# Two attention fronts of a four-layer kernel: 128 tokens split off, heads loaded by pairs, minima on three banks, idle products among them

**Trace summary.** One profiled execution on the slowest core, in us unless ns is written; L12 is line 12 of the kernel. 1 busy time (PEld: TensorE's weight loads), 2 busy tenths in 40 slices (PEclk: granted clock), 3 DMA queues, 4 the chain that ended last, 5 costly groups with the idle time before them and its releaser, 6 DMA issues.

```text
span 3266.5 us, 91164 instructions
## 1 busy us (share of the span) xinstructions
PE 2725.6 (83%) x39796; PEld 1432.6 (44%) x39796; DVE 1828.1 (56%) x3413; ACT 1427.1 (44%) x3099; POOL 647.8 (20%) x700
## 2 busy tenths in 40 slices
PE   3478888898878988789887888878988798887887
PEld 1365324742256412664136632365324652256412
DVE  4445665466654666537655366545675456654364
ACT  1244454435444364344734436334454335444262
POOL 0121221312112211212213122121221212112210
PEclk8699988998899988989979999799898999899997
DMA  3211222012220123201331022211222012220111
GB/s 101 62 22 50 44 72 55 15 49 48 76 50 13 49 50 77 55 5 53 66 84 30 13 78 70 54 22 50 42 75 55 15 50 48 75 47 14 49 43 42
DMA packets 243101, 161.00 MB, mean 49 GB/s; under 512 B 178440, under 2 KB 223752, under 8 KB 234256
## 3 DMA queue, kind: packets, MB, share of 16 engines
q1 hardware_dynamic: 226704, 134.19, 16.4%
q10 hardware_dynamic: 16000, 20.98, 2.8%
HBM read 107.85 MB, written 47.50 MB: 48 GB/s over the span
## 4 chain that ended last, share of the span: by engine, by line
PE 67%; DVE 17%; DMA 5%; issue 5%; ACT 3%; SPq 2%; POOL 0%; ACTq 0%; DVEq 0%
PE bank L973 7%; PE bank L679 6%; PE bank L1035 4%; PE bank L961 4%; PE bank L698 4%; PE bank L907 4%; PE bank L571 4%; PE bank L898 3%; PE bank L899 3%; PE bank L635 3%; PE bank L1014 3%; PE bank L1049 2%; PE bank L694 2%; PE bank L665 2%; DMA arenaA<-heads_scratch 2%
## 5 line engine op out<-in xcount | busy, mean ns | idle before, releaser
L1293 ACT ACTIVATE arenaB<-bank,arenaB 128x512 f32<-128x512 f32 x512 | 346.9, 685 | 137.2 <-DVE arenaB L1714 130.7
L1714 DVE TENSOR_REDUCE arenaB<-bank 128x2 f32<-128x1024 f32 x256 | 311.4, 1222 | 152.9 <-PE bank L961 152.9
L1500 DVE TENSOR_TENSOR arenaB<-bank,W 128x256 f32<-128x256 f32 x384 | 159.8, 422 | 341.3 <-PE bank L679 335.6
L679 PE MATMUL bank<-arenaB 64*64 64x64 f32 x6144 | 250.0, 235 | 68.1 <-DVE arenaA L1544 51.2
L1445 DVE SCALAR_TENSOR_TENSOR arenaA<-bank,W,arenaA 128x511 f32<-128x511 f32 (+2 forms) x384 | 286.3, 747 | 22.6 <-ACT arenaA L1130 4.4
L973 PE MATMUL bank<-arenaB 128*1 128x512 f32 x1024 | 271.4, 624 | 22.3 <-DVE arenaB L1719 22.3
L698 PE MATMUL bank<-arenaB 64*64 64x64 f32 x6144 | 247.3, 233 | 33.2 <-DVE arenaB L1500 16.2
L1901 POOL TENSOR_TENSOR arenaB<-arenaB,arenaA 128x512 f32<-128x512 f32 x120 | 152.0, 1272 | 617.5 <-DMA arenaA<-comb_scratch 376.5
L571 PE MATMUL bank<-W 128*128 128x512 f32 x548 | 273.8, 639 | 0.0
L1143 ACT ACTIVATE arenaB<-bank 128x256 f32<-128x256 f32 x384 | 146.8, 385 | 270.7 <-PE bank L698 222.2
L679 PEld LDWEIGHTS bank<-arenaB 64*64 64x64 f32 x6144 | 223.6, 148 | 92.2 <-DVE arenaA L1544 59.0
(11 more groups left out here) (234 smaller groups left out, 5037.9 us busy)
## 6 DMA issues: line engine op xcount, KB each, us to landing
arenaA<-comb_scratch SPq DMA_DIRECT2D x24, 1280.0 KB, 9.2
l_scratch<-arenaB SPq DMA_DIRECT2D x32, 512.0 KB, 2.6
arenaB<-gamma_scratch SPq DMA_DIRECT2D x16, 640.0 KB, 7.9
arenaB<-eg_scratch SPq DMA_DIRECT2D x32, 256.0 KB, 10.0
A<-l_scratch SPq DMA_DIRECT2D x512, 4.0 KB, 1.7
arenaB<-x_scratch SPq DMA_DIRECT2D x512, 4.0 KB
arenaA<-eg_scratch SPq DMA_DIRECT2D x16, 512.0 KB, 7.5
heads_scratch<-arenaB SPq DMA_DIRECT2D x64, 128.0 KB, 2.0
```

What stands on the lines that cost most here:

```text
L679: mm = pe.matmul(cell(bank, res_half(e, g), q), L[c][s, q, :], T[s, q, :], start=True, stop=True)
L1293: ex = sc.activation(Ering[i % 8], ps[PAIR_BANK[p % 3] + t][:, :], ACT.Exp, bias=mcol[:, i % 8:i % 8 + 1], scale=-1.0, accum_out=zcol[:, i ...
L1500: ve.tensor_tensor(Wm[:, 4 * g:4 * g + 4, :], group(bank, g).rearrange("a (q t) -> a q t", q=4), mask, ALU.mult).then_inc(w_ev.sem, 1)
L1714: ve.tensor_reduce(mcol[:, 2 * (p % 4):2 * (p % 4) + 2], both(bank), AX, ALU.min).then_inc(a_m.sem, 1)
```

**Old kernel.**

- time, median of 3: 3280.2 us (3275.74 to 3281.2)
- profiled execution: 3268.35 us, span 3266.5 us
- TensorE matmuls (PE): 2725.6 us busy, 83% of the span
- VectorE (DVE): 1828.1 us, 56%
- ScalarE (ACT): 1427.1 us, 44%
- GpSimd (POOL): 647.8 us, 20%
- mean granted clock of TensorE: 0.907
- chain that ended last: PE 67%, DVE 17%, DMA 5%, issue 5%, ACT 3%

**Computes.**

```python
x = x + _L0_attn_ref(_layernorm(x, axis=-1), ...)   # gated delta rule, 16 heads
x = x + _L0_ffn_ref(_layernorm(x, axis=-1), ...)    # 15 experts, top 3, and a shared one
x = x + _L1_attn_ref(_layernorm(x, axis=-1), ...)
x = x + _L1_ffn_ref(_layernorm(x, axis=-1), ...)

def _L1_attn_ref(X_embed, Wq, bq, Wk, bk, Wv, bv, Wo, bo):
    Q = X_embed @ Wq + bq
    K = X_embed @ Wk + bk
    V = X_embed @ Wv + bv
    Q = Q.reshape(N, heads, L, dh)          # the same for K, V
    Q = Q * scale
    K = K * scale
    scores = jnp.einsum('neax,nebx->neab', Q, K)
    A = jax.nn.softmax(scores, axis=2)
    Out = jnp.einsum('neab,neax->neax', A, V)
    Out = Out.reshape(N, L, H)
    return Out @ Wo + bo

def _L1_ffn_ref(x, router_prob, norm_w, norm_b, q_w, q_b, ...):
    for e in range(e_cnt):                  # e_cnt = 4
        xe = x[:, e * n:(e + 1) * n, :]
        xn = _layernorm(xe, norm_w, norm_b)
        m = d // 2 ** e
        xm = xn[..., :m]
        qs.append(jnp.einsum('bnm,dm->bnd', xm, q_w[:, :m]) + q_b)   # the same for k, v
    ...
    attn = jnp.einsum('bhqd,bhkd->bhqk', q, k) * scale
    attn = jax.nn.softmax(attn, axis=-1)
    attn_out = jnp.einsum('bhqk,bhkd->bhqd', attn, v)
    ...                                     # group e: out = attn_out[:, :m] @ o_w[:m, :m].T + o_b[:m], plus x
```

**Modification.**

- First attention: tokens 0 to 127 are normalised, projected, split, stored and read ahead of the other 384, with signals, scratch and a place on the partitions of their own. The scores of the first 8 pairs need only those 128. The gate's softplus of the next sequence moves on VectorE behind the splits.
- The copies of one part to its places in scratch become one transfer with a broadcast source instead of up to three; the order of the six products of parts is permuted for that.
- Nested attention: the norm's weight and scale are applied in one pass, and the norm's bias enters through twelve products of 128 columns, computed ahead of the projections, which accumulate onto them; the scales are signalled in two halves. The spread is read in four transfers of two heads each. The minima rotate over three banks instead of two; 23 of them instead of 18 stand ahead of the transposed scores. Behind each of the first 23 products stands an idle product of 128 columns.
- Each of the three later layer norms runs a one-column square root first, on ScalarE.

```diff
 PAIR_BANK = (0, 2, 6)
+NEG_BANK = (2, 3, 6)
+FIRST = 128
 NX = 4
...
-Q_PARTS, K_PARTS = (0, 0, 1, 0, 1, 2), (0, 1, 0, 2, 1, 0)
+Q_PARTS, K_PARTS = (0, 0, 0, 1, 1, 2), (1, 0, 2, 0, 1, 0)
+Q_PLACES, K_PLACES = (slice(0, 3), slice(3, 5), slice(5, 6)), (slice(1, 6, 2), slice(0, 5, 4), slice(2, 3))
 BASE = 8
...
-        QXrow, KXrow = (A[:, o:o + 2048].bitcast(BF16) for o in (8192, 10240))
-        QX, KX = (t.rearrange("a (g t) -> a g t", g=16) for t in (QXrow, KXrow))
+        QXrow, KXrow = ([A[x, o:o + 8 * z].bitcast(BF16) for x, o, z in places] for places in
+                        (((slice(0, 48), 8192, FIRST), (slice(64, 112), 8192, S - FIRST)),
+                         ((slice(0, 48), 8192 + 8 * FIRST, FIRST), (slice(64, 112), 8192 + 8 * (S - FIRST), S - FIRST))))
+        QX, KX = ([r.rearrange("a (g t) -> a g t", g=16) for r in t] for t in (QXrow, KXrow))
         QHrow, KHrow = (A[:, o:o + 2048].bitcast(BF16) for o in (12288, 14336))
         QH, KH = (t.rearrange("a (h t) -> a h t", h=8) for t in (QHrow, KHrow))
         Vflat = A[:, 8192:10240]
...
+        head_d = [nc.dram_tensor(f"heads_scratch{h}", [2, 6 * 128, z], BF16, kind="Internal").ap()
+                  for h, z in enumerate((FIRST, S - FIRST))]
         nest_d = nc.dram_tensor("nested_scratch", [2, 6 * 128, S], BF16, kind="Internal").ap()
         max_d = nc.dram_tensor("max_scratch", [32, 128], BF16, kind="Internal").ap()
...
-        def attn_store(eng, b, t, part):
+        def attn_store(eng, b, h, t, part):
 
             if part < 2:
-                eng.wait_ge(a_cast.sem, a_cast.at(b, 2 * part + 2 - t))
+                eng.wait_ge(a_cast.sem, a_cast.at(b, 4 * h + 2 * part + 2 - t))
             else:
-                eng.wait_ge(a_dve.sem, a_dve.at(b, 6 - t))
-            for i in range(6):
-                if (Q_PARTS, K_PARTS)[t][i] == part:
-                    eng.dma_start(head_d[t, :, 128 * i:128 * i + 128, :].rearrange("h r z -> r h z"),
-                                  (qsp, ksp)[t][part].rearrange("r (h z) -> r h z", h=2)).then_inc(a_wr[3 * t + part].sem, 16)
+                eng.wait_ge(a_dve.sem, a_dve.at(b, 6 * h + 6 - t))
+            tok = (slice(0, FIRST), slice(FIRST, S))[h]
+            eng.dma_start(head_d[h][t, :, :].rearrange("(i r) z -> r i z", i=6)[:, (Q_PLACES, K_PLACES)[t][part], :],
+                          (qsp, ksp)[t][part][:, tok].unsqueeze(1).broadcast_to([128, 3 - part, tok.stop - tok.start])
+                          ).then_inc(a_wr[h][3 * t + part].sem, 16)
 
         def nested_store(eng, b, t, part):
 
...
-            for i in range(6):
-                if (Q_PARTS, K_PARTS)[t][i] == part:
-                    eng.dma_start(nest_d[t, 128 * i:128 * i + 128, :], (qsp, ksp)[t][part]).then_inc(b_wr[3 * t + part].sem, 16)
-
-        def attn_reads(eng, b, t):
+            eng.dma_start(nest_d[t, :, :].rearrange("(i r) z -> r i z", i=6)[:, (Q_PLACES, K_PLACES)[t][part], :],
+                          (qsp, ksp)[t][part].unsqueeze(1).broadcast_to([128, 3 - part, S])).then_inc(b_wr[3 * t + part].sem, 16)
+
+        def attn_reads(eng, b, h, t):
 
             eng.wait_ge(f2_mm.sem, f2_mm.at(b, NE))
...
-                eng.dma_start((QXrow, KXrow)[t][64 * h:64 * h + 48, :],
-                              head_d[t, h, :, :].rearrange("(x g) z -> x (g z)", g=16)).then_inc(a_in[t][h].sem, 16)
+                stored = a_wr[h][3 * t + part]
+                eng.wait_ge(stored.sem, stored.at(b, 16))
+            eng.dma_start((QXrow, KXrow)[t][h], head_d[h][t, :, :].rearrange("(x g) z -> x (g z)", g=16)).then_inc(a_in[t][h].sem, 16)
 
         def nested_reads(eng, b, t):
 
             for part in range(3):
                 stored = b_wr[3 * t + part]
                 eng.wait_ge(stored.sem, stored.at(b, stored.per))
-            eng.dma_start((QHrow, KHrow)[t][0:96, :], nest_d[t, :, :].rearrange("(x g) z -> x (g z)", g=8)).then_inc(b_dma.sem, 16)
+            for k in range(4):
+                eng.dma_start((QHrow, KHrow)[t][0:96, 1024 * k:1024 * k + 1024],
+                              nest_d[t, :, :].rearrange("(x g) z -> x (g z)", g=8)[:, 1024 * k:1024 * k + 1024]
+                              ).then_inc(b_heads[k].sem, 16)
 
 
         @block.sync
...
-                attn_store(sp, b, 1, 0)
-                attn_store(sp, b, 0, 0)
-                attn_store(sp, b, 1, 1)
-                attn_reads(sp, b, 0)
+                attn_store(sp, b, 0, 1, 0)
+                attn_store(sp, b, 0, 0, 0)
+                attn_store(sp, b, 0, 1, 1)
+                attn_store(sp, b, 1, 1, 0)
+                attn_store(sp, b, 1, 0, 0)
+                attn_reads(sp, b, 0, 0)
+                attn_store(sp, b, 1, 1, 1)
+                attn_reads(sp, b, 1, 0)
                 if follow:
                     gate_stores(b + 1)
                     last_gammas(b + 1)
@@ -517,6 +529,7 @@
                 nested_store(sp, b, 1, 0)
                 nested_store(sp, b, 0, 0)
                 nested_store(sp, b, 1, 1)
+                nested_store(sp, b, 0, 2)
                 nested_reads(sp, b, 0)
                 for g in range(2):
...
-                mm.then_inc(ln_pe.sem, 1)
+                    mm.then_inc(ln_pe.sem, 1)
 
...
                 layer_norm(b, 2)
+                pe.wait_ge(xn_first.sem, xn_first.at(b, 1))
+                for k, name in enumerate(("wk", "wq")):
+                    pe.matmul(ps[2 + 4 * k][:, 0:FIRST], w(name), xn[:, 0:FIRST], start=True, stop=True).then_inc(a_mm.sem, 1)
                 pe.wait_ge(ln_dve.sem, ln_dve.at(b, 6))
-                for k, name in enumerate(("wk", "wq", "wv")):
-                    pe.matmul(ps[2 + k][:, :], w(name), xn[:, :], start=True, stop=True).then_inc(a_mm.sem, 1)
+                for k, name in enumerate(("wk", "wq")):
+                    pe.matmul(ps[3 + 4 * k][:, 0:S - FIRST], w(name), xn[:, FIRST:S], start=True, stop=True).then_inc(a_mm.sem, 1)
+                pe.matmul(ps[4][:, :], w("wv"), xn[:, :], start=True, stop=True).then_inc(a_mm.sem, 1)
                 keep_warm(12)
                 pe.wait_ge(a_in[0][0].sem, a_in[0][0].at(b, 16))
-                pe.wait_ge(a_dve.sem, a_dve.at(b, 6))
+                pe.wait_ge(a_dve.sem, a_dve.at(b, 12))
                 pe.wait_ge(a_act.sem, a_act.at(b, 1))
                 if follow:
...
                         pe.wait_ge(a_e.sem, a_e.at(b, p - 2))
-                    if p == NP // 2:
+                    if p == FIRST // 16:
                         pe.wait_ge(a_in[0][1].sem, a_in[0][1].at(b, 16))
                     for i in (2 * p, 2 * p + 1):
                         g, k, u = 4 * (i // 16) + i % 4, i // 4 % 4, i // 16 % 2
-                        r0 = 64 * (g // 8)
+                        h, r0 = (0, 0) if g < FIRST // 32 else (1, 64)
+                        z = 32 * g - FIRST * h
                         if k == 0:
                             pe.wait_ge(a_kx.sem, a_kx.at(b, g + 1))
                         mm = pe.matmul(ps[PAIR_BANK[p % 3] + i % 2][:, :],
                                        KXe[u][r0:r0 + 48, 512 * (i % 4) + 128 * k:512 * (i % 4) + 128 * k + 128],
-                                       QX[r0:r0 + 48, :, 32 * (g % 8):32 * (g % 8) + 32], start=True, stop=True)
+                                       QX[h][:, :, z:z + 32], start=True, stop=True)
                     mm.then_inc(a_s.sem, 1)
 
...
+                mean(b, 3)
+                for e in range(NX):
+                    m = D >> e
+                    for k, name in enumerate(("kw", "qw")):
+                        pe.matmul(ps[2 + k][:, 128 * e:128 * e + 128], w(name, p1=m),
+                                  w("nb", p1=m).broadcast_to([m, 128]), start=(e == 0), stop=False)
+                    pe.matmul(ps[4][:, 128 * e:128 * e + 128], w("nb", p1=m).broadcast_to([m, 128]),
+                              w("vw", p1=m), start=(e == 0), stop=False)
+                variance(b, 3)
+                keep_warm(1)
+                spread_scale(b, 3)
                 pe.wait_ge(b_xn.sem, b_xn.at(b, 1))
                 for k, name in enumerate(("kw", "qw")):
                     for e in range(NX):
                         m = D >> e
                         mm = pe.matmul(ps[2 + k][:, 128 * e:128 * e + 128], w(name, p1=m),
-                                       xn[0:m, 128 * e:128 * e + 128], start=True, stop=True)
+                                       xn[0:m, 128 * e:128 * e + 128], start=False, stop=(e == NX - 1))
                     mm.then_inc(b_mm.sem, 1)
                 for e in range(NX):
                     m = D >> e
                     mm = pe.matmul(ps[4][:, 128 * e:128 * e + 128], xn[0:m, 128 * e:128 * e + 128],
-                                   w("vw", p1=m), start=True, stop=True)
+                                   w("vw", p1=m), start=False, stop=(e == NX - 1))
                 mm.then_inc(b_mm.sem, 1)
                 keep_warm(10)
                 if follow:
```

(125 more changed lines are left out.)

10 lines of the change are left out of this document (removed).

**Effect.** Run time went down by 2.9%.

The changed kernel takes 3182.45 us (median of 4, 3176.81 to 3193.16) against 3277.97 us measured beside it, 96 us less: a ratio of 0.9714, 95% interval 0.9686 to 0.9743. The forecast was 3180 us. The profiled execution is the longest of the four, 3193.16 us.

The account below looks back on a forecast made before the run. Per sequence TensorE waits for transfers at two fronts, the first and the nested attention; elsewhere its own work stays. Gains of 14 us less 1.5 give 12.5 us, times 8 sequences 100 of 3280.2: 3180 us, range 3150 to 3224.

Parts of the forecast that it names:

- the first attention's front: Before the first scores: with 128 tokens ahead, the read lands near 1557, idle products bind, ending near 1559; 6.5 us off.
- half a microsecond of slow clock saved: First attention: TensorE no longer idles ahead of the scores, so 0.5 us of slow clock may go too.
- 5 us from an earlier start of the minima: Nested attention: projections and idle products end earlier, spreading by head pairs starts minima at once, 1261.85 to about 1256.5.
- minima at a pace of 0.69 us: Nested attention: the minima keep VectorE's pace of 0.69 us each.
- 1.5 us from fewer minima among the scores: Nested attention: 23 instead of 18 minima precede the scores, in a wait for row maxima, leaving fewer among them; 1.5 us.
- the 0.5 forecast for it: Nested attention: the idle product may lift the clock of 0.58, worth 0.5 us.
- The bias products' delay: Nested attention: bias products delay the variance about 1 us; one affine pass and half the scale spreading give that back.
- colliding transfers: 1.5 us taken off the sum for transfers that collide with the second stores and the gate's broadcasts.
- The strongest way to slower: Clock stays at half, 23 minima at 0.89 us, early reads queue, fronts gain nothing: 3317 us; chance of slower 0.03.

**Why the prediction was right, and which of its steps were not.**

**The main cause: the first attention's front no longer waits for a read.** With the first attention's part of the change put alone into the kernel before, the time falls by 51 us (3217.86 against 3268.97 us), of the 96 us measured for the whole change (83 us when it was run again). From the update of x to the first scores a sequence takes 19.9 us instead of 26.5. The forecast said that the early read would be asked for 12.5 us and land 18 us behind the update, so that the twelve idle products bind and 6.5 us a sequence go. In the trace the read is asked for 12.1 us (1520.17 - 1508.11) and GpSimd copies 17.2 us behind the update, the idle products end at 19.9 us, and 50.5 us / 8 = 6.3 us a sequence went. This step held, with its mechanism and its size. The 384 later tokens were in time as well: GpSimd copies their first keys at 1534.23, 6.3 us behind the first scores at 1527.96, and VectorE takes the eighth pair, the last of the early tokens, 14.5 us behind them.

That part holds more than the split of 128 tokens: stores with a broadcast source, a square root ahead of the norm, the softplus moved. They were not run apart. The trace speaks for the split. The idle products end 19.9 us behind the update where they ended 20.3 us behind it, so the shorter norm is worth 0.4 us of the 6.3. And the other 384 tokens, which are stored in the new way too, but behind the early ones, are copied 26.1 us behind the update, no earlier than all 512 were in the kernel before (1564.95 - 1539.17 = 25.8 us):

```profile
1539.17 0.75 DVE L1681 SCALAR_TENSOR_TENSOR x<-bank,W,x 128x512 f32<-128x512 f32 x1 [2.10 <-PE bank L907]
...
1564.95 4.49 POOL L1908 COPY arenaB<-arenaA 48x512 bf16<-48x512 bf16 x8 [29.11 <-DMA arenaA<-heads_scratch]
```

**Missed: half a microsecond of slow clock saved.** The forecast said that scores which follow the idle products at once spare a slow stretch. The stretch moved. It had begun 1.4 to 3.1 us ahead of the first scores in seven of the eight sequences; in the changed kernel's profile it begins 4.0 to 5.3 us behind them. Windows of 4 us of the changed kernel from its first scores on (stretch, length, busy us by engine, then TensorE's granted clock, DMA share and GB/s):

```profile
1528.00:1532.00 4.00, 2.03 (x9) 0.55 (x8) 3.40 (x3) 2.14 (x7) 0.00 (x0) 1.00 1.02 163
1532.00:1536.00 4.00, 3.79 (x11) 0.42 (x12) 2.65 (x6) 3.90 (x11) 1.77 (x4) 0.66 0.91 112
1536.00:1540.00 4.00, 4.00 (x10) 0.31 (x10) 1.59 (x3) 2.32 (x8) 0.53 (x1) 0.50 0.03 3
1540.00:1544.00 4.00, 4.00 (x11) 0.33 (x8) 2.29 (x4) 1.72 (x5) 1.50 (x3) 0.56 0.12 12
```

TensorE fills the three pairs of banks at full clock and then stands for VectorE's and ScalarE's first tiles, 2.03 us busy in 4; behind that the clock falls from 1.00 to 0.50 and stays there for some 10 us in this sequence, for 3 to 14 in others. The Trainium skill, "TensorE: Matmul & The Clock Gate", Part 1, gives half rate as the state of an idle array; the trace agrees in its direction, though the array was not idle throughout but busy for half of the 4 us. The 32 pairs and their end took 493.1 us over eight sequences before and 494.6 to 504.1 us in six profiles with the early tokens, so 0.2 to 1.4 us a sequence were lost instead of 0.5 won; a profile with the old front took 496.9 us, so the lower end is within chance. A part of the largest loss is a new wait of VectorE, which comes in two of the eight sequences of that profile, 2.67 and 0.58 us. The longer one in its timeline:

```profile
1181.19 0.29 DVE L1788 TENSOR_TENSOR arenaB<-arenaB 128x128 f32<-128x128 f32 x1 [2.67 <-DMA arenaB<-rowsum_scratch]
```

The scores have come forward and the gate's transfers of the next sequence have not, so the first row sums' store queues behind them.

**Missed by more than half: 5 us from an earlier start of the minima.** The forecast took the spread by pairs of heads for the bound and let all behind the start follow. Measured is 27.9 us before and 26.0 us after from the update of x to the first minimum, 2 us. First, another wait binds the start. The rows of the first two heads had landed 21.4 to 24.8 us behind the update, where the whole spread had taken 26.3 to 28.9 us; but the ten idle products, run partly at half clock, end later, at 1238.95 in the sequence read here, and six of the eight sequences wait for them. Second, an earlier start is worth next to nothing there. With four idle products fewer the minima started 1.4 us earlier a sequence than in the changed kernel, and the way to the transposed scores was just as long, 321.0 us over eight sequences against 321.0 and 322.0 us. In that kernel the row maxima then stood ready for 14 us in all, since SyncE, whose queue takes them to device memory, was still issuing 16 small reads. In the changed kernel's sequence those reads end at 1249.40, just 0.6 us ahead of the maxima's store:

```profile
1231.82 1.74 SPq L384 DMA_DIRECT2D arenaA<-nested_scratch  x4
1233.60 0.51 SPq L462 DMA_DIRECT2D l_scratch<-arenaB  x1
...
1241.98 7.42 SPq L470 DMA_DIRECT2D A<-l_scratch  x16
...
1249.67 0.27 ACT L1346 ACTIVATE mrow<-bank 16x128 bf16<-16x128 f32 x1 [21.42 <-PE bank L1051]
...
1249.97 0.31 SPq L538 DMA_DIRECT2D max_scratch<-mrow  x1
1251.29 0.23 SPq L540 DMA_DIRECT2D arenaA<-max_scratch  x1
```

In the two sequences whose minima started earliest behind the update, the maxima waited 2.5 and 1.4 us. The small reads wait for a store that was issued at 1233.60, behind four of the spread's reads, and landed 8.4 us later. The Trainium skill, "DMA: Bandwidth & Descriptors", queues, rings and completion order, says that each of the 16 engines takes the descriptors of one queue in ring order; the 8.4 us of this store, against a median of 2.7 us for its kind, agree. That another queue for the maxima's store would make the early start pay is argued from the trace and was not tried.

**Missed: minima at a pace of 0.69 us.** The forecast let VectorE keep its pace. The 23 minima came one every 0.60 us, with the idle product at a clock of 1.00 and without it at 0.64 (13.6 us each time), so a third bank is enough for it and the clock is not needed; whether two banks at full clock would do as well was not run. In the sequence read here 23 minima stand between the first of them and the transposed scores in 13.7 us, where 18 stood in 14.3 us; at the old pace 23 would take 15.9 us by an estimate (23 x 0.69). The forecast's sum has no term for this gain.

**Missed in its cause: 1.5 us from fewer minima among the scores.** The stretch from the first transposed scores to the last product with V lost more than forecast, 273.5 to 242.5 and 246.1 us, 3.4 to 3.9 us a sequence. But with 18 minima ahead, and so 14 instead of 9 among the scores, it is 247.9 us: their number is worth 0.2 to 0.7 us a sequence. With the idle product taken out it is 254.0 us: the idle product is worth 1.0 to 1.4 us, more than the 0.5 forecast for it. The rest, 19.5 us over eight sequences that remain without it, has no experiment of its own. A part of it is clock as well: the time at half clock in this stretch fell from 97 to 67 us even without the idle product. In the changed kernel's two profiles five sequences without slow clock took 29.9 us for it and one with 10.2 us at half clock 32.1 us, so an estimate from these gives 0.22 us for each us at half clock, some 7 us for those 30. With 2 to 5 us for the number of minima, 8 to 11 us would be left for the third bank, with which VectorE takes a minimum every 0.61 us among the scores where it took one every 0.71 us; a kernel with two banks was not run, so that is argued, not shown.

**The bias products' delay** was to be given back by the shorter norm. At full clock it was: the way from the update of x to the nested projections takes 8.7 us a sequence with them and 8.9 us without. But where TensorE runs partly at half clock it takes 10.0 to 11.8 us (15.5 in one case), and that came in 35 of 48 sequences with the new norm against 3 of 16 without: over eight sequences the way took 76.0 and 71.3 us in the two profiles without the new norm and 77.1 to 87.4 us in the six with it. Why the clock is slow there more often stays open.

**The sum.** Forecast: 6.5 + 0.5 + 5 + 1.5 + 0.5 less 1.5 us for colliding transfers, 12.5 us a sequence. By the stretches of the two profiles of the changed kernel the front gave 6.3 us, the pairs behind it lost 1.4 and 0.2, the way to the transposed scores gave 2.2 and 2.1 and what lies behind them 3.9 and 3.4, together 11.0 and 11.6 us, which is 88 and 93 us over eight sequences; all the rest of the kernel took 13 and 1 us more in these profiles, which its differences of up to 20 us between profiles cover. The collisions are in these numbers: the new row-sum wait and the waits of the maxima's store come to 7 us in one profile and 6 in the other, 0.8 to 0.9 us a sequence. The total came out right partly by luck, through errors that cancel: too much for the minima's start, too little for the stretch behind. The nested attention's part alone gave 31 us (3230.88 against 3261.78 us), just over half of what the forecast had for it, 7 us a sequence. **The strongest way to slower**, a minimum's product and an idle one at half clock at 0.89 us, did not come: the clock held at 1.00 and the pair took 0.60 us.

**What to carry to other kernels.**

Where a whole engine waits for a trip through device memory, send the part ahead that the first tiles need, and check from the trace which filler or queue ends last then; here the part of the change that does this was worth 51 us of 3269. Ask of an earlier start what the first thing behind it waits for: the minima began sooner, and the row maxima stood in another engine's queue. A clock held at full speed pays only in stretches that TensorE paces; over the minima, which VectorE paces, 0.64 or 1.00 made no difference.

**What the runs showed of the hardware that was not expected.**

- A product of 128 columns in float32 behind each one of 512 columns in bfloat16, a pair every 0.60 us, keeps the granted clock at 1.00 over 13.8 us; without it the clock is 0.64 over 13.6 us, with TensorE shown as busy for 11.2 us of them.
- Coming straight from 10.46 us of idle products at full clock, TensorE was busy for 2.03 of the next 4 us, still at 1.00; in the 4 us behind those the clock fell to half (0.66 on the mean), although TensorE was busy for 3.79 of them.
- In the changed kernel a row-sum store issued behind the gate's broadcasts took 8.7 us from its issue at 1168.86 until the read behind it could be issued at 1177.57.
